# Expert stage with eight buffers for gathered rows and for results instead of four

**Profiler page.** The page is one execution under the profiler, slowest core; times in us unless marked ns, Lnnn a source line. Parts: engine busy times, 40 slices in busy tenths (PEclk is TensorE's granted clock), DMA queues, the critical chain, the costliest instruction groups (busy, mean ns, idle before and its releaser), DMA issues.

```text
span 1541.0 us, 25250 instructions
## 1 busy us (share of the span) xinstructions
PE 1372.5 (89%) x6876; PEld 1008.0 (65%) x6877; DVE 969.5 (63%) x2077; ACT 914.3 (59%) x1842; POOL 378.1 (25%) x592
## 2 busy tenths in 40 slices
PE   5989999999587999999999999999997769899886
PEld 5958888888564666656566566565663347677764
DVE  4347677767575777778787677777777643333332
ACT  4113333333326899989888898888997733333322
POOL 0002222221106011110011110111103036567664
PEclk9999999999687999999999999999998689999998
DMA  5022222225433254452444424354346287688766
GB/s 150 1 89 78 94 82 88 89 88 191 164 87 84 68 133 98 90 131 54 124 96 103 123 59 127 81 123 102 76 97 176 16 242 144 113 149 153 134 123 102
DMA packets 96812, 166.44 MB, mean 108 GB/s; under 512 B 25339, under 2 KB 33659, under 8 KB 95459
## 3 DMA queue, kind: packets, MB, share of 16 engines
q1 hardware_dynamic: 64992, 113.69, 26.5%
q0 software_dynamic: 27136, 46.23, 17.8%
q10 hardware_dynamic: 4611, 5.74, 1.3%
HBM read 62.71 MB, written 52.58 MB: 75 GB/s over the span
## 4 chain that ended last, share of the span: by engine, by line
PE 64%; DMA 10%; issue 9%; DVE 6%; ACT 6%; POOL 3%; POOLq 1%; ACTq 0%; DVEq 0%; SPq 0%
PE banks L208 13%; PE banks L209 12%; PE banks L210 12%; PE banks L986 8%; PE banks L949 6%; DMA out_dram<-plain,score_bias 6%; PE banks L969 6%; ACT plain L704 2%; ACT banks L694 2%; DMA h_rows<-plain 1%; POOL out_dram L559 1%; DVE plain L1401 1%; DMA plain<-h_rows,score_bias 1%; PE banks L862 1%; POOL plain L547 1%
## 5 line engine op out<-in xcount | busy, mean ns | idle before, releaser
L208 PE MATMUL banks<-parts 128*128 128x512 f32 (+4 forms) x1096 | 447.2, 408 | 29.7 <-DVE plain L1488 8.3
L209 PE MATMUL banks<-parts 128*128 128x512 f32 (+4 forms) x1096 | 430.3, 393 | 0.0
L210 PE MATMUL banks<-parts 128*128 128x512 f32 (+4 forms) x1096 | 429.5, 392 | 0.0
L1401 DVE TENSOR_REDUCE plain<-banks 128x1 f32<-128x512 f32 x512 | 329.7, 684 | 72.5 <-PE banks L949 57.9
L694 ACT ACTIVATE banks<-banks,plain 128x512 f32<-128x512 f32 x512 | 339.5, 663 | 44.4 <-DVE plain L1401 38.1
L704 ACT ACTIVATE plain<-banks 128x1024 f32<-128x1024 f32 x256 | 262.8, 1026 | 48.3 <-PE banks L969 32.9
L208 PEld LDWEIGHTS banks<-parts 128*128 128x128 f32 (+1 forms) x1096 | 211.7, 193 | 75.8 <-issue 33.2
L210 PEld LDWEIGHTS banks<-parts 128*128 128x128 f32 (+1 forms) x1096 | 211.3, 193 | 45.6
L949 PE MATMUL banks<-parts 96*128 96x512 f32 x512 | 209.3, 448 | 35.0 <-ACT banks L694 28.1
L209 PEld LDWEIGHTS banks<-parts 128*128 128x128 f32 (+1 forms) x1096 | 212.3, 194 | 37.7
L969 PE MATMUL banks<-parts 104*128 104x512 f32 x512 | 177.8, 429 | 22.4 <-ACT plain L704 15.1
(11 more groups left out here) (184 smaller groups left out, 1630.8 us busy)
## 6 DMA issues: line engine op xcount, KB each, us to landing
parts<-parts SPq DMA_DIRECT2D x384, 128.0 KB, 2.3
plain<-in_x_dram SPq DMA_DIRECT2D x32, 256.0 KB, 2.6
out_dram<-plain SPq DMA_DIRECT2D x32, 256.0 KB, 2.0
h_rows<-plain SPq DMA_DIRECT2D x32, 256.0 KB, 2.0
parts<-h_rows SPq DMA_DIRECT2D x8, 1024.0 KB
parts<-plain SPq DMA_DIRECT2D x8, 1024.0 KB
out_dram<-plain POOLq DMA_DIRECT2D x16, 512.0 KB
parts<-expert_weights ACTq DMA_DIRECT2D x4, 1024.0 KB, 12.2
```

Of the source, the lines that this page charges most:

```text
L208: pe.matmul(out, stat[0], mov[0], start=first, stop=False)
L209: pe.matmul(out, stat[0], mov[1], start=False, stop=False)
L210: return pe.matmul(out, stat[1], mov[0], start=False, stop=last)
L1401: dve.tensor_reduce(nmx[:, k, t:t + 1], bank[SB[t]][:], AX.X, ALU.max, negate=True).then_inc(q["f_max"], 1)
```

**Old kernel.**

| | before |
|---|---|
| median of 3 runs | 1526.77 us (1525.5 to 1529.42) |
| the profiled execution's own time | 1542.64 us |
| its span in the profile | 1541.0 us |
| TensorE busy over the span | 1372.5 us (89%) |
| VectorE, ScalarE, GpSimd busy | 969.5, 914.3, 378.1 us |
| mean granted TensorE clock | 0.947 |
| gathers, L547: GpSimd time of one | 0.99 us |
| accumulating stores, L559: GpSimd time of one | 1.58 us, 72 of them |

**Reference program.**

```python
x = x + xattn(layernorm(x), ctx_1024, ...)
n = layernorm(x)                                   # (8, 512, 512)
attn_out = self_attention(n)                       # 16 heads of 32
gate = softmax(n @ W_gate + b_gate)                # 8 experts
top_g, top_i = top_k(gate, 2)
combine = sum(one_hot(top_i, 8) * top_g[..., None], axis=2)
expert_out = einsum('bsd,edf->bsef', n, W_experts) + b_experts
x = x + attn_out + einsum('bsef,bse->bsf', expert_out, combine)
```

**Patch.** There are eight row buffers and eight result buffers in place of four each. The four new row buffers lie over an attention buffer that the last attention product reads, and so are filled after it (`f_pv`). The gathers run eight blocks ahead of the stores, and blocks 4 to 7 are gathered after the last attention store is issued. A store waits for the one eight blocks earlier to have landed; the wait for all earlier ones at an expert's last and first block stays. The hardware loops take eight blocks per turn (NB stays 72, a multiple of both 4 and 8).

```diff
@@ -157,7 +157,7 @@
         sc = sb("sc", [P, 2, W])
 
         NB = B * T * 2 + NE - 1
-        NB += -NB % 4
+        NB += -NB % 8
         NT = B * T
         temp = [area(plain, 3 * C * D + T * D + i * NT * NE + (D * 2 if i >= 4 else 0), NT, NE) for i in range(10)]
         rec = sbias[:, 0:2 * NT * 3].rearrange("p (k t c) -> p k t c", k=2, c=3)
...
@@ -180,8 +180,10 @@
         p2 = 2 * C * D
         be_all = area(plain, p2, NE * D)
         p2 += NE * D
-        rows = [area(plain, p2 + D * i, D) for i in range(4)]
-        ysb = [area(plain, p2 + D * (4 + i), D) for i in range(4)]
+
+        NY = 8
+        rows = [area(plain, p2 + D * i if i < 4 else D * (i - 4), D) for i in range(NY)]
+        ysb = [area(plain, p2 + D * (4 + i), D) for i in range(NY)]
         col = sb("col", [P, 2, 4])
         glog = sb("glog", [P, B * T, NE])
 
...
@@ -416,7 +418,7 @@
 
 
             for i in range(NB):
-                sp.wait_ge(q[f"m_added{i % 4}"], 16 * (i // 4 + 1))
+                sp.wait_ge(q[f"m_added{i % NY}"], 16 * (i // NY + 1))
                 sp.sem_inc(q["m_done"], 1)
 
         @block.gpsimd
...
@@ -541,11 +543,11 @@
 
             def fetch(i):
 
-                if i >= 4:
-
-                    pool.wait_ge(q["m_tr"], i - 3)
-                pool.indirect_dma_start(out=rows[i % 4], out_offset=None, in_=h2_dram,
-                                        in_offset=bass.IndirectOffsetOnAxis(ap=lst[:, i, 0:1].bitcast(U32), axis=0)).then_inc(q[f"m_rows{i % 4}"], 16)
+                if i >= NY:
+
+                    pool.wait_ge(q["m_tr"], i - NY + 1)
+                pool.indirect_dma_start(out=rows[i % NY], out_offset=None, in_=h2_dram,
+                                        in_offset=bass.IndirectOffsetOnAxis(ap=lst[:, i, 0:1].bitcast(U32), axis=0)).then_inc(q[f"m_rows{i % NY}"], 16)
 
             def add(i):
 
...
@@ -557,16 +559,19 @@
                     pool.sem_inc(q["pool_went_on"], 1)
                 pool.wait_ge(q["m_y"], i + 1)
                 pool.indirect_dma_start(out=out_rows, out_offset=bass.IndirectOffsetOnAxis(ap=lst[:, i, 0:1].bitcast(U32), axis=0),
-                                        in_=ysb[i % 4], in_offset=None, compute_op=ALU.add).then_inc(q[f"m_added{i % 4}"], 16)
+                                        in_=ysb[i % NY], in_offset=None, compute_op=ALU.add).then_inc(q[f"m_added{i % NY}"], 16)
 
             for i in range(4):
                 fetch(i)
             attended(B - 1, 1)
+            pool.wait_ge(q["f_pv"], 2 * B * NG)
+            for i in range(4, NY):
+                fetch(i)
 
             pool.wait_ge(q["f_att_out"], 16 * 2 * B)
             for i in range(NB):
-                if i + 4 < NB:
-                    fetch(i + 4)
+                if i + NY < NB:
+                    fetch(i + NY)
                 add(i)
 
         @block.scalar
...
@@ -758,12 +763,12 @@
             def weighted(i, k, n):
 
                 act.wait_ge(q["m_sum"], i + 1)
-                act.activation(ysb[k % 4], ysb[k % 4], ACT.Copy, scale=lst[:, bass.ds(i, 1), 1]).then_inc(q["m_y"], 1)
+                act.activation(ysb[k % NY], ysb[k % NY], ACT.Copy, scale=lst[:, bass.ds(i, 1), 1]).then_inc(q["m_y"], 1)
 
             def blocks(n, part):
-                for k in range(4):
-                    i = 4 * n + k
-                    if not (part == "first" and k == 0) and not (part == "last" and k == 3):
+                for k in range(NY):
+                    i = NY * n + k
+                    if not (part == "first" and k == 0) and not (part == "last" and k == NY - 1):
                         rows_hi(i + 1, (k + 1) % 2)
                     if part != "first" or k:
                         weighted(i - 1, k - 1, n)
...
@@ -773,10 +778,10 @@
             for e in range(EARLY, NE):
                 expert_hi(e, range(C))
             blocks(0, "first")
-            with act.Fori(1, NB // 4 - 1) as n:
+            with act.Fori(1, NB // NY - 1) as n:
                 blocks(n, "middle")
-            blocks(NB // 4 - 1, "last")
-            weighted(NB - 1, 3, NB // 4 - 1)
+            blocks(NB // NY - 1, "last")
+            weighted(NB - 1, NY - 1, NB // NY - 1)
 
         @block.tensor
         def _(pe):
...
@@ -1045,18 +1050,18 @@
             o_turn(B - 1, NG - 1)
 
             def rows_turn(i, n, k):
-                pe.wait_ge(q[f"m_rows{k % 4}"], n * 16 + 16)
+                pe.wait_ge(q[f"m_rows{k % NY}"], n * 16 + 16)
                 for c in range(C):
-                    last = pe.transpose(bank[k % 2][:, c * P:(c + 1) * P], rows[k % 4][:, c * P:(c + 1) * P], ident[:])
+                    last = pe.transpose(bank[k % 2][:, c * P:(c + 1) * P], rows[k % NY][:, c * P:(c + 1) * P], ident[:])
                 last.then_inc(q["m_tr"], 1)
 
             def blocks(n, part):
-                for k in range(4):
-                    i = 4 * n + k
-                    if part != "last" or k < 3:
+                for k in range(NY):
+                    i = NY * n + k
+                    if part != "last" or k < NY - 1:
 
                         await_ge(pe, "m_hT", i)
-                        rows_turn(i + 1, n + (k + 1) // 4, k + 1)
+                        rows_turn(i + 1, n + (k + 1) // NY, k + 1)
                     pe.wait_ge(q["m_hT"], i + 1)
                     await_ge(pe, "m_sum", i - 1)
                     e = pe.value_load(bexp[0:1, bass.ds(i, 1)], min_val=0, max_val=NE - 1)
...
@@ -1336,7 +1341,7 @@
                 then(dve.tensor_tensor(big, kk[:].unsqueeze(2).broadcast_to([P, NB, NE]), ends.unsqueeze(1).broadcast_to([P, NB, NE]), ALU.is_equal))
                 then(dve.tensor_reduce(is_end, big, AX.X, ALU.max))
                 then(dve.tensor_tensor(alone, is_end[:, 0:NB - 1], is_end[:, 1:NB], ALU.max))
-                then(dve.tensor_scalar(alone, alone, 3.0, -3.0, ALU.mult, ALU.add))
+                then(dve.tensor_scalar(alone, alone, float(NY - 1), float(1 - NY), ALU.mult, ALU.add))
                 then(dve.tensor_tensor(alone, alone, kk[:, 0:NB - 1], ALU.add))
                 then(dve.tensor_scalar(order[:, 0:NB - 1], alone, 1.0, None, ALU.max))
 
...
@@ -1476,15 +1481,15 @@
                                   full(gT[k][:, 0].rearrange("p c n -> p (c n)")), ALU.subtract).then_inc(q["m_hT"], 1)
 
             def blocks(n, part):
-                for k in range(4):
-                    i = 4 * n + k
-                    if not (part == "first" and k == 0) and not (part == "last" and k == 3):
+                for k in range(NY):
+                    i = NY * n + k
+                    if not (part == "first" and k == 0) and not (part == "last" and k == NY - 1):
                         rows_lo(i + 1, (k + 1) % 2)
 
                     e = dve.value_load(bexp[0:1, bass.ds(i, 1)], min_val=0, max_val=NE - 1)
                     dve.wait_ge(q["m_full"], i + 1)
 
-                    await_ge(dve, "m_done", i - 3)
+                    await_ge(dve, "m_done", i - NY + 1)
                     dve.tensor_tensor(ysb[k], bank[2 + k % 2][:], be_all[:, bass.ds(e * D, D)], ALU.add).then_inc(q["m_sum"], 1)
 
             for i in range(2):
```

More of the change, by code:

```diff
@@ L195, in program @@
         in_list in_be ew_moved in_ew0 in_ew1 in_ew2 in_ew3 in_ew4 in_ew5 in_ew6 in_ew7 m_early_hi m_ehi m_elo m_rows0 m_rows1
-        m_rows2 m_rows3 m_tr m_hi m_hT m_full m_sum m_y m_added0 m_added1 m_added2 m_added3 m_done z_scat0 z_scat1 f_att_out x1_out0 x1_out1 x1_out2 x1_out3
+        m_rows2 m_rows3 m_rows4 m_rows5 m_rows6 m_rows7 m_tr m_hi m_hT m_full m_sum m_y m_added0 m_added1 m_added2 m_added3 m_added4 m_added5 m_added6 m_added7 m_done z_scat0 z_scat1 f_att_out x1_out0 x1_out1 x1_out2 x1_out3
         h2_out0 h2_out1""".split()
@@ L1072, in _ @@
             blocks(0, "first")
-            with pe.Fori(1, NB // 4 - 1) as n:
+            with pe.Fori(1, NB // NY - 1) as n:
                 blocks(n, "middle")
-            blocks(NB // 4 - 1, "last")
+            blocks(NB // NY - 1, "last")
         @block.vector
@@ L1495, in _ @@
             blocks(0, "first")
-            with dve.Fori(1, NB // 4 - 1) as n:
+            with dve.Fori(1, NB // NY - 1) as n:
                 blocks(n, "middle")
-            blocks(NB // 4 - 1, "last")
+            blocks(NB // NY - 1, "last")
 _INS = ("x", "ctx_1024", "L0_xattn_Wq", "L0_xattn_bq", "L0_xattn_Wk", "L0_xattn_bk", "L0_xattn_Wv", "L0_xattn_bv",
```

**Effect.** Run time stayed within half a per cent, down by 0.32%.

The changed kernel took 1522.04 us (median of 12 runs, 1517.52 to 1525.83) beside 1527.22 us of the kernel before (median of 12). The ratio is 0.9968, with a 95% interval of 0.9955 to 0.9981: 5.2 us less, between 2.9 and 6.9 us.

The account below looks back on a forecast made before the run. The prediction took GpSimd's queue of gathers and stores to set the stage's pace. Its terms, 5.4 + 3.9 - 2.8 = 6.5 us off 1526.8, gave 1520.3 us, range 1513 to 1528.

Parts of the forecast that it names:

- GpSimd's queue sets the pace of the expert stage: Expert stage: GpSimd issues one gather and one accumulating store per block and sets the pace; TensorE, busy 257.75 of 308.00 us, has room.
- Four gathers of 1.29 us leave the queue, worth 3.9 us: Four gathers move into GpSimd's 12.86 us wait for the attention store; three steps near the end shorten by 1.29 us each.
- The run-ahead takes 5.4 us of the stores' waits for ScalarE away: Accumulating stores: with TensorE further ahead, 4.3 + 1.1 = 5.4 us of 20.6 us in 15 waits for ScalarE go.
- The larger part, 4.3 us: Eleven of the 15 store waits for ScalarE hold 4.3 us above the 0.30 us gap, claimed to go.
- The other part of the term, 1.1 us from shorter pauses: Four ScalarE waits are pauses of 3.1 to 3.4 us, 0.3 longer than the others; 1.1 us claimed to go.
- The moved gathers delay the first store by 2.8 us, as the DMA engines are full: Before the first store: 1 MB of gathers delays bias rows and attention store by 1.05 MB / 382 GB/s = 2.8 us.
- A gain of over 0.3%: Whole kernel: faster by over 0.3%, chance 0.64; within 0.3% had 0.26, slower by over 0.3% had 0.10.
- The way to a slower kernel: Expert stage: more overlap lengthens each of 18 pauses by 0.7 us, 12.6 us in all, kernel 1533 us; slower by over 0.3%: 0.10.

**Why the prediction was right in its sum and wrong in two of its terms.**

In the expert stage GpSimd's queue issues one gather and one accumulating store per block. Most stores start 3.17 us after the one before. A "pause" below is one of the 18 longer steps, of some 5.8 us, most of them where a store has to wait until all earlier ones have landed.

**GpSimd's queue sets the pace of the expert stage: right.** With a third of the stage's matmul products left out the kernel took 0.9962 of the time before, within the intervals the same as the changed kernel (0.9968). With four result buffers instead of eight VectorE waited 124 us for a free one, and the kernel took 0.9962 as well. The chain of waits gives TensorE 66% over the whole kernel; that is a figure of all stages, and in this one TensorE had the time to spare. A step of the queue is one gather and one store, 3.17 us, also with the products left out. The Trainium skill has this case in "Perfetto Trace Analysis", section 'What "DMA-bound" means': a kernel can be bound by the sequencer that issues the DMAs. By that page the issuing engine's track is then solid with DMA slices, and the trace agrees between the pauses, where GpSimd is busy 2.57 of 3.17 us with only 0.30 us gaps.

**Four gathers of 1.29 us leave the queue, worth 3.9 us: right, and this is the main cause of the gain.** With eight row buffers and the gathers eight blocks ahead, but the four extra gathers issued only after the attention store had landed, the kernel took 1529.3 us, 1.0011 of the time before. With them issued ahead of that landing it took 1521.1 us (with four result buffers, on the same chip) and 1522.0 us (the change itself). They fill 8.2 us in which GpSimd otherwise only waits (12.86 us idle before, 4.79 us after). At the end of the stage three more store-to-store steps have no gather, and take 1.88 us instead of 3.17 us. That is 3 x 1.29 = 3.9 us of the 5.2 us; the share is read from a trace, and the whole gain is what the runs measured. The runs differ by 7 to 8 us, and the four late gathers put only 4.7 us ahead of the first store; the remaining 2.5 to 3.5 us stay open.

**The run-ahead takes 5.4 us of the stores' waits for ScalarE away: the mechanism was right for its larger part, the size too large.** The larger part, 4.3 us, were short waits between the pauses, and they did go. What the steps between the pauses took beyond 3.17 us (beyond 1.87 us where no gather stands between the stores) sums to 4.0, 4.5, 1.3 and 4.4 us in the four traces with gathers four blocks ahead, and to nothing in the four with gathers eight blocks ahead. The results were ready 15.2 us before their stores instead of 2.0 us. What this is worth in the kernel's time was not measured by itself. The timed gain less the 3.9 us leaves 1.3 us, and at most 3.0 us by the interval. With the four gathers issued late the run-ahead is there too (16.9 us), yet the kernel was 1.9 us slower than before (1529.26 beside 1527.40 us), where 4.7 us of gathers ahead of the first store less 3.9 us at the end make 0.8 us; the pauses of its one trace are 3.5 us longer than after the change, and why is open.

The other part of the term, 1.1 us from shorter pauses, came from a misreading of the wait list. The list of before names ScalarE for four pauses, 13.1 of its 20.6 us. But the scaled results of these four were ready 3.2 to 3.3 us before their stores (1307.69 us for the store at 1310.98 us), just as the idle time began. What ended the wait was the landing of the earlier stores, and TensorE's longer lead did not shorten it. The 18 pauses sum to 103.3 to 106.3 us in the four traces with gathers four blocks ahead and to 104.0 to 107.5 us in the four with eight (104.0 us after the change). The term was read from a single trace, and between two traces of one kernel the pauses alone move by 3 us.

**The moved gathers delay the first store by 2.8 us, as the DMA engines are full: wrong.** This is the step that failed. From the start of the bias load to the first store both kernels took 18.8 us, and the bias load landed after 15.7 us instead of 16.0. In the other traces the first store came 18.1 and 18.7 us after the bias load with the gathers moved, and 18.5, 18.5 and once 21.8 us without. DMA issues of before, then of after (KB each, median us from issue to landing):

```profile
plain<-in_L_ffn_b_experts_dram SPq DMA_DIRECT2D x1, 2048.0 KB, 16.0
```

```profile
plain<-in_L_ffn_b_experts_dram SPq DMA_DIRECT2D x1, 2048.0 KB, 15.7
...
plain<-h_rows,score_bias POOLq DMA_INDIRECT x72, 4.4
out_dram<-plain,score_bias POOLq DMA_INDIRECT x72, 5.0
```

The prediction took the window in which the engines were full (share 1.11, 382 GB/s) for the whole wait. Its last part was not full. Windows of the kernel before, then of the kernel after (length, busy us and instructions of PE, PEld, DVE, ACT and POOL, granted clock, DMA share, GB/s):

```profile
1254.00:1258.00 4.00, 0.00 (x0) 0.00 (x0) 1.59 (x3) 0.27 (x1) 0.99 (x1) 0.77 0.48 89
```

```profile
1236.00:1241.00 5.00, 1.57 (x9) 1.07 (x8) 4.78 (x3) 2.38 (x2) 3.09 (x2) 1.00 1.02 378
1241.00:1245.00 4.00, 0.00 (x0) 0.00 (x0) 1.56 (x3) 0.84 (x2) 0.81 (x1) 0.69 1.05 317
```

Just ahead of its first store the kernel before moved 89 GB/s at a share of 0.48; the changed kernel moves 317 GB/s at 1.05 in that place. As the bias load and the attention store landed about as early as before, the added megabyte went in there, behind them. GpSimd's own price was visible and harmless: three of the four gathers took 1.84 to 2.52 us of its time instead of 1.0 us, in a time in which it would have idled.

So the forecast of 1520.3 us came near 1522.0 us in part by luck: the run-ahead was taken 4.1 us too high and the delay 2.8 us too high, with opposite signs. As measured it is 3.9 + 1.3 - 0 = 5.2 us, where 1.3 us is the remainder, against 5.4 + 3.9 - 2.8 = 6.5 us as forecast. A gain of over 0.3% was given the highest chance; 0.32% was measured, and its interval, 0.19% to 0.45%, lies on both sides of that border. The way to a slower kernel, each of the 18 pauses longer by 0.7 us as gathers and stores overlap more, did not come: they sum to 104.0 us, within what the two traces of before have (106.3 and 103.3 us).

The pauses remain the larger cost: 104.0 us, where 15 steps of 3.17 us and 3 of 1.87 us would take 53.2 us, so some 51 us of the stage. The program has them so that the accumulating stores to the same rows don't overlap. The Trainium skill, in "DMA: Bandwidth & Descriptors", section "Rules for kernel authors", says of an accumulating DMA beside another access of the same bytes that it reads its destination and writes it later, that another write that lands in between is lost, and that the earlier DMA's semaphore has to be waited for. No run here tried to go without the waits. The same page, section "Anatomy of one DMA", fits 2.0 us plus bytes / 436 GB/s for a DMA issued by GpSimd, which would be an estimated 2.6 us for 256 KB; the trace has 5.0 us from a store's issue to its landing, and the pauses follow the trace.

**What to carry to other kernels.**

Where one queue issues everything, sum its own instructions over the stage before counting waits of the compute engines: here 72 stores and 64 gathers set the end, and a third of the matmul products was free. More buffers gave nothing by themselves (1.0002 of the time with eight result buffers alone, 1.0011 with eight of both and the gathers issued late). What paid was that they let part of the queue's work be done in a time in which the queue had to wait anyway, so look for such a time and move as many instructions there as buffers allow. Before a wait is counted as a gain, look up when the engine that the list names had ended: four long waits here were put down to ScalarE, whose results had been ready for 3.2 to 3.3 us. And take a term smaller than the scatter between two traces of one kernel (here 3 us in a sum of waits) as unknown.

**What was not expected of the hardware.**

A megabyte of gathers, issued while the DMA engines moved 380 GB/s, delayed neither the bias load (15.7 us to landing, 16.0 before) nor, by more than half a microsecond, the attention store ahead of it in the same queue: the next gather, which waits for that store's landing, started 14.75 us after its issue, and 14.31 us before the change.

The issue time of an indirect gather on GpSimd isn't a constant. The first of the four moved gathers took 1.05 us and the others 2.52, 1.84 and 1.90 us. Full DMA engines alone don't explain it, as two gathers of 0.95 us were issued at 400 GB/s a few microseconds earlier. What differs is VectorE, which was idle beside those two and busy all the time beside the long ones, with subtractions of 128 x 2048 elements. Windows of the changed kernel (columns as above), over the two short gathers and over the longest one:

```profile
1222.86:1225.07 2.21, 2.21 (x16) 0.59 (x12) 0.00 (x0) 0.00 (x0) 1.90 (x2) 0.50 1.04 400
```

```profile
1232.54:1235.06 2.52, 2.52 (x14) 2.08 (x14) 2.52 (x2) 2.52 (x2) 2.52 (x1) 1.00 1.12 379
```

ScalarE and TensorE's weight loads were busier there too, and no run changes one of them alone, so the cause isn't shown.

Stores issued every 1.88 us instead of 3.17 us were followed by a longer pause: 6.37 us after the change, and 6.33 to 6.62 us in the other three traces with gathers eight blocks ahead, where the same pause took 5.92 to 6.01 us in the four traces with gathers four blocks ahead. So about half a microsecond of what the missing gathers gave was taken back. The close stores need not be the cause: the pause ahead of the 55th store, with no close stores ahead of it, grew as well, from 5.37 to 5.71 us to 6.58 to 6.76 us in the same two groups of traces. Why is open.
